# A graph network layer on one core: direct indices for step 0, the threshold search in four groups, node steps three iterations behind

## The chip, the core and the metric

One core of a Trainium2 chip runs the whole program. The metric is device time in microseconds (us), the median of several executions. The engines are TensorE (PE; its weight loads are PEld), VectorE (DVE), ScalarE (ACT), GpSimd (POOL) and SyncE (SP); each works through its own queue in order, and semaphores order them against each other.

## The reference

There are 100,000 nodes with 128 features and 50,000 edges sorted by destination; everything is float32.

```python
msg_in = concat([h[src], h[dst], w[:, None]], axis=1)
msg = relu(msg_in @ W1 + b1) @ W2 + b2
agg = segment_max(msg, dst, num_segments=n)      # 0 where a node has no edge
upd = relu(concat([h, agg], axis=1) @ U1 + c1) @ U2 + c2
x   = layernorm(x + upd)
```


## The kernel before

**Two kinds of steps.** Edges are worked in 98 edge steps of 512 (`EB`), nodes in 98 node steps of 1024 (`NB`, two halves b = 0 and 1). An edge step gathers 512 source and 512 destination rows (`gathers`, L438, eight indirect DMAs of 128 rows by GpSimd), turns them on TensorE (`transpose_edges`, L576; ScalarE copies them out as xdT and xsT, L690 and L691), forms the hidden layer (`message_hidden`, L592 to L595, with a small matmul for weight and bias first), its ReLU h on ScalarE (L695), the message (`messages`, L599), a running maximum over edges of equal destination (VectorE's scan in `running_max`, L933), adds b2 (`biased_max`, L710, giving aggb), and multiplies by the aggregate's half of U1 (`edge_share`, L608). `share_rows` (L701 to L705) copies that share with the destination's number to agu and writes it to a DRAM table, agu_d.

A node step loads its rows (`node_load`, L305) and, for each of its eight tiles, a window of 128 rows of agu_d (`window_loads`, L329 to L332: the starts are read from `win_i` into registers, four at a time, then four loads are issued). VectorE compares the windows' destination numbers with the node numbers (`match`, L943 and L946, giving the 0/1 matrix lm), TensorE turns the node rows (`transpose_nodes`, L585), multiplies by the other half of U1 and adds lm times window (`node_hidden`, L615 and L618), ScalarE takes the ReLU hn (`node_relu`, L719), TensorE multiplies by U2 (`node_updates`, L629 for the bias, L631), VectorE adds the residual and takes statistics (`residual`, L956 to L965), ScalarE the root (`root`, L723), and VectorE normalises (`normalise`, L972 and L975). SP stores the result (`store`).

**Order.** Every engine runs the same `iteration(i, u)`: iteration k holds edge step k and node step k - DELAY, with DELAY = 4, so there are 102 iterations: 4 with edges alone, 94 with both, 4 with nodes alone. The order of pieces in an iteration is written out by hand for each engine. On TensorE it is

```python
message_hidden(k); transpose_nodes(node, 1); node_hidden(node, 0); messages(k)
edge_share(k - 1); node_updates(node, 0); node_hidden(node, 1)
transpose_edges(k + 1); transpose_nodes(node + 1, 0); node_updates(node, 1)
```

A node step's windows hold rows of edge steps up to one past its own number, so `window_loads(s)` waits for the write of agu_d by step s + 1. SP issues, in an iteration, the window loads of the next node step, a node load, two small loads for the edge step two ahead (`aux_load`), and the store of an earlier node step. Four buffers of each kind are used in turn.

**Head.** The edge lists are loaded, a flag says whether they are sorted (they are; the branch that sorts is not taken), index tables are turned on TensorE (`turn_tables`) and copied (`table`), and ScalarE copies each step's indices from them (`gather_rows`, L673). Where the windows start is found by a threshold search on the sorted list: VectorE compares 896 thresholds with the block ends (`locate`, L889 to L902), TensorE gathers the blocks by matmul (`cuts`, L568, 56 matmuls), VectorE counts (`positions`, L909 to L913), SP sends the result through DRAM (L368 to L370) to get it on one partition, and VectorE clamps it (`windows`, L919 to L925). These stand in iterations 0, 1 (`cuts` ahead of message 1; `positions`) and 2.

Of the kernel before, what the change touches and what calls it, by code (L numbers as in the profile page):

```python
# [5 lines left out]
P = 128  # L6


def build(nc, x, src, dst, edge_weight, W1, b1, W2, b2, U1, c1, U2, c2, out):
# [14 lines left out]
    DELAY = 4  # L24
# [17 lines left out]
    SEEN = 2 * EB  # L42

    with ExitStack() as ctx:
# [39 lines left out]
        thr_i = sb("thr_i", [P, KQ, P], i32)  # L84
        thr = sb("thr", [P, KQ * P])
# [7 lines left out]
        bound_i, bound = sb("bound_i", [1, STEPS + 15, J], i32), sb("bound", [1, KN])  # L93
        pos = sb("pos", [1, KN])
        win = sb("win", [1, KN])
# [59 lines left out]

        padded = sem("padded")
# [23 lines left out]
        win_in = [[sem(f"win_in{k}_{h}") for h in range(2)] for k in range(R)]  # L180
        gi_ok = sem("gi_ok")
# [78 lines left out]
        def _(sp):  # L260
# [15 lines left out]

            sp.wait_ge(padded, 1)
# [12 lines left out]
            with sp.If(unsorted > 0):  # L290
                with sp.Fori(0, E // CW) as c:
                    sp.wait_ge(chunk_free, c + 1)
                    sp.dma_start(chunk[:, :], dst[ds(c * CW, CW)].rearrange("(a e) -> a e", a=1)
                                 .broadcast_to([P, CW])).then_inc(chunk_in, 16)
                sp.wait_ge(moved_out, 16 * 3 * CH * P)
                load_edges(*(t.rearrange("e a -> (e a)") for t in (src_d, dst_d, w_d)), sorted_in, sorted_in, sorted_in)
# [97 lines left out]
        def _(pool):  # L394
# [8 lines left out]
            pool.iota(thr_i[:, :, :], pattern=[[P, KQ], [P * KQ, P]], base=0, channel_multiplier=0)  # L403
            pool.iota(thrc_i[:, :], pattern=[[P, KQ]], base=0, channel_multiplier=P * KQ)
# [9 lines left out]
            with pool.If(unsorted > 0):  # L414
                for c in range(CH):
                    pool.iota(place_i[:, c * P:(c + 1) * P], pattern=[[1, P]], base=c * P * P,
                              channel_multiplier=P)
                pool.iota(chunk[:, :], pattern=[[1, CW]], base=0, channel_multiplier=0).then_inc(iota_ok, 1)
                pool.sem_inc(moved_free, 1)
                with pool.Fori(0, CH * P) as c:  # L420
                    pool.wait_ge(moved_ok, c + 1)
                    pool.nop(nofuse=True)
                    for k, t in ((1, src_d), (2, dst_d), (3, w_d)):
                        pool.indirect_dma_start(t[:, :], bass.IndirectOffsetOnAxis(ap=moved[:, 0:1], axis=0),
                                                moved[:, k:k + 1], None, bounds_check=E - 1, oob_is_err=False
                                                ).then_inc(moved_out, 16)
                    pool.wait_ge(moved_out, (c + 1) * 48)
                    pool.nop(nofuse=True)
                    pool.sem_inc(moved_free, 1)

            def gathers(i, u):
                pool.wait_ge(gi_ok, R * i + u + 1)
# [112 lines left out]
        def _(pe):  # L545
# [16 lines left out]
            def cuts():  # L562

                pe.wait_ge(where_ok, 1)
                for q in range(KQ):
                    bk = (pZn[0], pZn[1], pHn)[q // 3][:, (q % 3) * (P + 1):(q % 3 + 1) * (P + 1)]
                    for c in range(CH):
                        last = nc.tensor.matmul(bk, where[:, c, q * P:(q + 1) * P], du[:, c, :],  # L568
# [66 lines left out]
            def iteration(i, u):  # L635
                node, node_next = at(i, u, -DELAY), at(i, u, 1 - DELAY)
                edge_next, edge_past = at(i, u, 1), at(i, u, -1)
                if isinstance(i, int) and R * i + u == 1:
                    cuts()
# [18 lines left out]

            pe.wait_ge(tables_ok, 2)
# [8 lines left out]
        def _(act):  # L668
# [5 lines left out]

            act.wait_ge(consts_ok, 1)
# [49 lines left out]
            def iteration(i, u):  # L725
                node, node_next, node_past = at(i, u, -DELAY), at(i, u, 1 - DELAY), at(i, u, -DELAY - 1)
                edge_next, edge_past = at(i, u, 1), at(i, u, -1)
# [9 lines left out]
                if real(*edge_past):  # L737
                    if isinstance(i, int) and R * i + u == 1:
                        act.wait_ge(tables_ok, 3)
                    share_rows(*edge_past)  # L740
                if real(i, u):
                    biased_max(i, u)
                if real(*node):
                    node_relu(*node, 1)
                    root(*node, 0)
                if real(*edge_next):
# [21 lines left out]
        def _(dve):  # L768
# [45 lines left out]
            with dve.If(unsorted > 0):  # L814
# [41 lines left out]
                dve.wait_ge(sorted_in, 16 * 12)  # L856
# [9 lines left out]

            table(1, ends_t[:, 0, :], pXs)
# [5 lines left out]

            nc.vector.tensor_scalar(maskr[:, :, :].rearrange("r c l -> r (c l)"), lastf[:, :], NEG, None, ALU.mult)
            dve.wait_ge(edge_weight_in, 16 * 3)
            three_parts([wp[:, :, a, :] for a in range(3)], wrow[:, :, :])
            dve.nop(nofuse=True)
            dve.sem_inc(scratch_ok, 1)
# [6 lines left out]
            def locate():  # L885

                dve.wait_ge(iota_ok, 1)
                for t, t_i in ((thr[:, :], thr_i[:, :, :].rearrange("p q k -> p (q k)")), (thrc[:, :], thrc_i[:, :])):
                    link(nc.vector.tensor_scalar(t, t_i, float(SHIFTED * P), float(-SHIFT), ALU.is_ge, ALU.mult))  # L889
                    link(nc.vector.tensor_tensor(t, t, t_i, ALU.add))  # L890
# [3 lines left out]
                for c in range(CH):  # L894
                    link(nc.vector.tensor_scalar(where[:, c, :], thr[:, :], nextf[:, c:c + 1], None, ALU.is_le))
                    last = nc.vector.scalar_tensor_tensor(out=where[:, c, :], in0=thr[:, :], scalar=du[:, c, 0:1],
                                                          in1=where[:, c, :], op0=ALU.is_gt, op1=ALU.mult)
                last.then_inc(where_ok, 1)
# [3 lines left out]
                nc.vector.tensor_copy(bound[:, :], bound_i[:, :, :].rearrange("p t j -> p (t j)")[:, 0:KN])  # L902

            def positions():

                dve.wait_ge(cut_done, 1)
                for q in range(KQ):
                    bk, o = (pZn[0], pZn[1], pHn)[q // 3], (q % 3) * (P + 1)
                    link(nc.vector.tensor_scalar(below[:, :], bk[:, o:o + P], thrc[:, q:q + 1], None, ALU.is_lt,  # L909
                                                 ALU.add, accum_out=at_thr[:, q:q + 1]))  # L910
                    link(nc.vector.tensor_tensor(at_thr[:, q:q + 1], at_thr[:, q:q + 1], bk[:, o + P:o + P + 1],
                                                 ALU.add))
                nc.vector.tensor_scalar(at_thr[:, :], at_thr[:, :], float(-P), 0.0, ALU.add, ALU.max  # L913
                                        ).then_inc(pos_ok, 1)

            def windows():

                dve.wait_ge(pos_in, 16)
                link(nc.vector.tensor_scalar(bound[:, :], bound[:, :], float(ROWS - P), None, ALU.min))  # L919
                link(nc.vector.tensor_tensor(win[:, :], pos[:, :], bound[:, :], ALU.min))  # L920
                nc.vector.tensor_copy(win_i[:, :], win[:, :]).then_inc(win_ok, 1)
                blocks = STEPS * J + 1
                link(nc.vector.tensor_tensor(bound[:, 0:blocks], pos[:, 1:blocks + 1], win[:, 0:blocks], ALU.subtract))
                link(nc.vector.tensor_reduce(worst[:, :], bound[:, 0:blocks], mybir.AxisListType.X, ALU.max))
                nc.vector.tensor_scalar(flags[0:1, 1:2], worst[:, :], float(P), None, ALU.is_gt).then_inc(flag_ok, 1)  # L925
# [53 lines left out]
            def iteration(i, u):  # L979
# [3 lines left out]
                if isinstance(i, int) and R * i + u < 3:  # L983
                    (locate, positions, windows)[u]()
# [11 lines left out]

            run(dve, iteration)
# [22 lines left out]
```

## Time and profile before

| | |
|---|---|
| median of three runs | 1179.8 us (1179.67 to 1181.22) |
| profiled execution | 1181.45 us; span from first to last instruction 1179.6 us |
| TensorE busy | 1106.2 us, 94% of the span; mean granted clock 0.988 |
| VectorE, GpSimd, ScalarE busy | 80%, 66%, 50% |
| DMA | 248.36 MB, mean 211 GB/s |

The profile describes one execution. Busy times of engines overlap; the end of a matmul in it is modelled, its start is recorded. A wait is put down to what came last.

### The profile page before, as it was taken

The page shows a single profiled execution, that of the slowest core. Times are in us where ns is not written, and L with a number is a line of the kernel's source. Part 1 is how long each engine was busy: PE and PEld are TensorE (multiplying, and loading weights), DVE is VectorE, ACT ScalarE, POOL GpSimd, SP SyncE. Part 2 cuts the span into 40 slices and gives each one's busy share as a digit, 9 for nine tenths or more (in the row PEclk, how much of TensorE's full clock was granted, in tenths as well). Part 3 has the DMA queues.
Part 4 walks back from the last instruction along what each step waited for, and adds up shares of the span by engine and source line. Part 5 has one row for each costly group of instructions (what it writes and reads, how often), then busy time and mean ns, then how long its engine had stood idle before and what let it go on. Part 6 is the DMA issues. An engine that isn't in the chain of part 4 may idle for free.

```text
span 1179.6 us, 27771 instructions
## 1 busy us (share of the span) xinstructions
PE 1106.2 (94%) x6733; PEld 854.8 (72%) x6832; DVE 944.7 (80%) x3311; ACT 585.8 (50%) x1276; POOL 775.8 (66%) x799
## 2 busy tenths in 40 slices
PE   2579999999999999999999999999999999999972
PEld 1457777777777777777777777777777777777762
DVE  3468888888888888888888888888888888888884
ACT  1145555555555555555555555555555555555531
POOL 6777777777776676776777776766766767764000
PEclk9899999999999999999999999999999999999997
DMA  5158787878877877777878778778778787787551
GB/s 167 47 149 220 230 225 231 235 220 232 240 214 228 238 208 231 225 219 234 219 219 237 219 222 236 213 226 233 224 220 233 214 232 221 222 234 211 167 166 57
DMA packets 266765, 248.36 MB, mean 211 GB/s; under 512 B 37163, under 2 KB 204102, under 8 KB 266735
## 3 DMA queue, kind: packets, MB, share of 16 engines
q1 hardware_dynamic: 187789, 169.39, 49.7%
q0 software_dynamic: 25088, 51.43, 15.9%
q10 hardware_dynamic: 53858, 27.21, 8.0%
q8 instruction: 10, 0.16, 0.1%
q14 instruction: 20, 0.16, 0.0%
HBM read 169.50 MB, written 78.41 MB: 210 GB/s over the span
## 4 chain that ended last, share of the span: by engine, by line
PE 91%; DVE 3%; DMA 1%; issue 1%; ACT 1%; SPq 1%; POOL 0%; ACTq 0%; DVEq 0%
PE pZn L631 16%; PE pHn L618 14%; PE pHn L615 14%; PE pAU L608 7%; PE pM L599 7%; PE pXdH L593 7%; PE pXdH L595 7%; PE pXn L585 7%; PE pXs L576 4%; PE pXdH L576 4%; PE pXdH L592 2%; PE pZn L629 2%; PE pZn L568 1%; DMA agw<-agu_d 1%; DMA agu_d<-agu 0%
## 5 line engine op out<-in xcount | busy, mean ns | idle before, releaser
L438 POOL DMA_INDIRECT xs<-in_x_dram,gi x392 | 376.8, 961 | 182.5 <-issue 111.6
L438 POOL DMA_INDIRECT xd<-in_x_dram,gi x392 | 391.9, 1000 | 119.6 <-issue 118.0
L618 PEld LDWEIGHTS pHn<-lm,agw 128*128 128x128 f32 x1568 | 206.8, 192 | 94.1 <-issue 94.1
L975 DVE TENSOR_SCALAR on<-on,mv,rstd 128x128 f32<-128x128 f32 x784 | 226.7, 366 | 7.1
L719 ACT ACTIVATE hn<-pHn,c1c 128x512 f32<-128x512 f32 x196 | 134.7, 687 | 167.5 <-PE pHn L618 164.1
L631 PE MATMUL pZn<-u,hn 128*128 128x128 f32 x1568 | 206.6, 275 | 8.8 <-ACT hn L719 3.9
L631 PEld LDWEIGHTS pZn<-u,hn 128*128 128x128 f32 x1568 | 206.0, 192 | 7.2
L618 PE MATMUL pHn<-lm,agw 128*128 128x128 f32 x1568 | 207.5, 275 | 0.0
L615 PE MATMUL pHn<-xnT,u1a 128*128 128x512 f32 x392 | 201.3, 595 | 0.0
L956 DVE TENSOR_TENSOR on<-pZn,xn 128x512 f32<-128x512 f32 x196 | 134.8, 688 | 72.1 <-PE pZn L631 70.7
L933 DVE TENSOR_TENSOR_SCAN agg<-mk,agg,pM 128x512 f32<-128x512 bf16 x97 | 124.1, 1280 | 74.1 <-PE pM L599 74.1
L960 DVE BATCH_NORM_STATS2 stats<-on 128x6 f32<-128x128 f32 x784 | 171.0, 281 | 6.7
L695 ACT ACTIVATE h<-pXdH,b1c 128x512 f32<-128x512 f32 x98 | 67.3, 687 | 196.5 <-PE pXdH L595 194.7
L946 DVE TENSOR_TENSOR lm<-node_f,near 128x512 f32<-128x512 f32 x196 | 135.6, 692 | 6.7
L608 PEld LDWEIGHTS pAU<-u1b,aggb 128*128 128x128 f32 x784 | 102.9, 192 | 46.4 <-issue 46.4
L585 PEld LDWEIGHTS pXn<-ident,xn 128*128 128x128 f32 x784 | 95.2, 141 | 49.6 <-issue 49.6
L585 PE MATMUL pXn<-ident,xn 128*128 128x128 f32 x784 | 117.9, 273 | 0.0
L715 ACT COPY xnT<-pXn 128x512 f32<-128x512 f32 x196 | 115.2, 588 | 0.0
L701 ACT COPY agu<-pAU 128x512 f32<-128x512 f32 x98 | 57.3, 585 | 109.6 <-PE pAU L608 109.6
L599 PE MATMUL pM<-h,w 128*128 128x512 f32 x196 | 100.7, 596 | 3.1 <-ACT h L695 3.1
L608 PE MATMUL pAU<-u1b,aggb 128*128 128x128 f32 x784 | 103.3, 275 | 0.0
L593 PE MATMUL pXdH<-xdT,w1b 128*128 128x512 f32 x196 | 101.0, 597 | 1.5 <-ACT xdT L690 1.4
(102 smaller groups left out, 1085.3 us busy)
## 6 DMA issues: line engine op xcount, KB each, us to landing
agw<-agu_d SPq DMA_DIRECT2D x784, 64.5 KB
xn<-in_x_dram SPq DMA_DIRECT2D x98, 512.0 KB, 5.6
out_dram<-on SPq DMA_DIRECT2D x97, 512.0 KB
agu_d<-agu ACTq DMA_DIRECT2D x98, 258.0 KB
mk<-mask_d SPq DMA_DIRECT2D x98, 128.0 KB
xs<-in_x_dram,gi POOLq DMA_INDIRECT x392
xd<-in_x_dram,gi POOLq DMA_INDIRECT x392
w<-wpart_d SPq DMA_DIRECT2D x98, 9.0 KB
```

Source lines behind the costliest of these rows:

```text
L438: pool.indirect_dma_start(rows[:, u, j, :], None, x[:, :], bass.IndirectOffsetOnAxis(ap=gi[:, u, k, j:j + 1], axis=0)).then_inc(gathered[u ...
L585: last = nc.tensor.transpose(pXn[:, j * P:(j + 1) * P], xn[:, u, b * G + j, :], ident[:, :])
L593: nc.tensor.matmul(pXdH[:, :], w1b[:, :], xdT[:, :], start=False, stop=False)
L599: nc.tensor.matmul(pM[:, :], w2[:, :], h1[:, :], start=True, stop=True).then_inc(e_msg, 1)
L608: last = nc.tensor.matmul(pAU[:, j * P:(j + 1) * P], aggb[:, j * P:(j + 1) * P], u1b[:, :], start=True, stop=True)
L615: nc.tensor.matmul(pHn[:, :], u1a[:, :], xnT[:, b, :], start=True, stop=False)
L618: last = nc.tensor.matmul(pHn[:, :].rearrange("p (g j q) -> p j g q", j=G, q=P // G)[:, j], agw[:, u, b * G + j, 0:D], lm[:, b * G + j, :] ...
L631: last = nc.tensor.matmul(pZn[b][:, j * P:(j + 1) * P], hn[:, b, j * P:(j + 1) * P], u2[:, :], start=False, stop=(j == G - 1))
L946: nc.vector.tensor_tensor(lm[:, b * G:(b + 1) * G, :], node_f[:, b * G:(b + 1) * G, :], near[:, b, :].rearrange("p (g a) -> p g a", a=1).b ...
L956: nc.vector.tensor_tensor(z, pZn[b][:, :].rearrange("p (g d) -> p g d", g=G), xn[:, u, b * G:(b + 1) * G, :], ALU.add).then_inc(added, 1)
L960: last = nc.vector.bn_stats(stats[:, b, g, :], z[:, g, :])
L975: last = nc.vector.tensor_scalar(z[:, g, :], z[:, g, :], mv[:, b, g, 0:1], rstd[:, b, g:g + 1], ALU.subtract, ALU.mult)
```

## The change

It sets DELAY to 3, moves `edge_share` and `share_rows` into the iteration of their own edge step, splits the threshold search into four groups of 256, 256, 256 and 128 thresholds whose pieces are spread over the first iterations, and loads the row numbers of edge step 0 straight from the edge lists. `locate` now stands ahead of VectorE's iterations, `cuts(0)` ahead of everything but the table transposes on TensorE. The split of the edge weights and the mask come ahead of the tables.

```diff
-    DELAY = 4
+    DELAY = 3
+    CUTS = ((0, 1), (2, 3), (4, 5), (6,))
...
@@ SP @@
             def iteration(i, u):
-                if isinstance(i, int) and R * i + u == 2:
-                    sp.wait_ge(pos_ok, 1)
-                    sp.dma_start(pos_d.rearrange("(p q) -> p q", q=KQ), at_thr[:, :]).then_inc(pos_out, 16)
-                    sp.wait_ge(pos_out, 16)
-                    sp.dma_start(pos[0:1, :], pos_d.rearrange("(a k) -> a k", a=1)).then_inc(pos_in, 16)
+                if isinstance(i, int) and 1 <= R * i + u <= len(CUTS):
+                    g = R * i + u - 1
+                    q0, q1 = CUTS[g][0], CUTS[g][-1] + 1
+                    sp.wait_ge(pos_ok, g + 1)
+                    sp.dma_start(pos_d[q0 * P:q1 * P].rearrange("(q p) -> p q", p=P), at_thr[:, q0:q1],
+                                 allow_slow_non_contiguous=True).then_inc(pos_out, 16)
+                    sp.wait_ge(pos_out, 16 * (g + 1))
+                    sp.dma_start(pos[0:1, q0 * P:q1 * P], pos_d[q0 * P:q1 * P].rearrange("(a k) -> a k", a=1)
+                                 ).then_inc(pos_in, 16)
...
+                    if isinstance(i, int) and R * i + u == HEAD * R - 1:
+                        sp.wait_ge(win_ok, len(CUTS))
...
@@ GpSimd @@
+            pool.wait_ge(gi_in, 32)
             def gathers(i, u):
-                pool.wait_ge(gi_ok, R * i + u + 1)
+                if reused(i) or u > 0:
+                    pool.wait_ge(gi_ok, R * i + u)
...
@@ TensorE @@
-            def cuts():
-                pe.wait_ge(where_ok, 1)
-                for q in range(KQ):
+            def cuts(g):
+                pe.wait_ge(where_ok, g + 1)
+                if g > 1:
+                    pe.wait_ge(pos_ok, g - 1)
+                for q in CUTS[g]:
...
-                if isinstance(i, int) and R * i + u == 1:
-                    cuts()
...
                     messages(i, u)
-                if real(*edge_past):
-                    edge_share(*edge_past)
                 if real(*node):
+                    if isinstance(i, int) and R * i + u == DELAY:
+                        pe.wait_ge(pos_ok, len(CUTS))
                     node_updates(*node, 0)
                     node_hidden(*node, 1)
+                if real(i, u):
+                    edge_share(i, u)
                 if real(*edge_next):
                     transpose_edges(*edge_next)
+                if isinstance(i, int) and R * i + u < len(CUTS) - 1:
+                    cuts(R * i + u + 1)
...
+            cuts(0)
             pe.wait_ge(tables_ok, 2)
             transpose_edges(0, 0)
...
@@ ScalarE @@
+            for k, a in ((0, src), (1, dst)):
+                act.dma_start(gi[:, 0, k, :], a[0:EB].rearrange("(g p) -> p g", p=P),
+                              allow_slow_non_contiguous=True).then_inc(gi_in, 16)
...
-            for u in range(R):
+            for u in range(1, R):
                 gather_rows(0, u)
...
-                if real(*edge_past):
-                    share_rows(*edge_past)
                 if real(i, u):
                     biased_max(i, u)
                 if real(*node):
                     node_relu(*node, 1)
                     root(*node, 0)
+                if real(i, u):
+                    share_rows(i, u)
                 if real(*edge_next):
                     edge_rows_T(*edge_next)
...
@@ VectorE, iteration @@
                     running_max(i, u)
-                if isinstance(i, int) and R * i + u < 3:
-                    (locate, positions, windows)[u]()
+                if isinstance(i, int) and 1 <= R * i + u <= len(CUTS):
+                    windows(R * i + u - 1)
+                if isinstance(i, int) and R * i + u < len(CUTS):
+                    positions(R * i + u)
...
+            locate()
             run(dve, iteration)
```

In `locate` the comparisons run group by group on the integer thresholds, of which only the last 128 are shifted; `positions(g)` and `windows(g)` work on a group's columns, and the clamp is one instruction instead of three. The check of the window widths (`worst`) stays once, after the last group.

## Rows read from the trace of the kernel before

**Rows 1.** busy time, from the profile's page: us, share of the span, instructions
```profile
PE 1106.2 (94%) x6733; PEld 854.8 (72%) x6832; DVE 944.7 (80%) x3311; ACT 585.8 (50%) x1276; POOL 775.8 (66%) x799
```

**Rows 2.** four stretches: busy us by engine, granted clock, DMA share, GB/s
```profile
45.00:50.00 5.00, 5.00 (x28) 5.00 (x29) 1.45 (x4) 0.00 (x0) 3.95 (x4) 0.61 0.13 39
...
50.00:53.00 3.00, 3.00 (x29) 3.00 (x28) 0.00 (x0) 0.00 (x0) 2.22 (x3) 1.00 0.18 49
...
605.26:605.76 0.50, 0.50 (x6) 0.46 (x6) 0.50 (x1) 0.26 (x1) 0.22 (x1) 1.00 0.01 3
...
1123.00:1150.00 27.00, 21.65 (x137) 17.55 (x137) 22.13 (x92) 7.58 (x18) 0.00 (x0) 0.94 0.55 154
```

**Rows 3.** the chain that ended last, head and loop: start, us, what
```profile
12.96 1.23 POOL xs L438
...
21.99 2.83 DMA xd<-in_x_dram,gi
...
44.98 7.51 PE pZn L568 x48
...
75.72 1.02 PE pXdH L593 x2
...
86.81 0.22 PE pXdH L592
...
1112.38 0.22 PE pXdH L592
```

**Rows 4.** the same chain in the tail
```profile
1119.00 5.66 DMA agu_d<-agu
...
1126.17 0.35 SPq L332
...
1127.88 2.88 DMA agw<-agu_d
...
1141.06 0.24 DVE near L943
```

**Rows 5.** timeline of one middle iteration: start, us, engine, line, instructions, wait before
```profile
588.28 0.38 PE L592 MATMUL pXdH<-w,wc 128*128 128x512 bf16 x1
...
591.51 1.05 PE L618 MATMUL pHn<-lm,agw 128*128 128x128 f32 x8
...
592.61 0.69 ACT L719 ACTIVATE hn<-pHn,c1c 128x512 f32<-128x512 f32 x1 [0.84 <-PE pHn L618]
...
593.26 1.05 PE L608 MATMUL pAU<-u1b,aggb 128*128 128x128 f32 x8
...
593.47 1.28 DVE L933 TENSOR_TENSOR_SCAN agg<-mk,agg,pM 128x512 f32<-128x512 bf16 x1 [0.54 <-PE pM L599]
...
594.36 0.59 ACT L701 COPY agu<-pAU 128x512 f32<-128x512 f32 x1 [1.06 <-PE pAU L608]
...
595.20 0.42 ACTq L705 DMA_DIRECT2D agu_d<-agu  x1
```

**Rows 6.** timeline of TensorE in the tail
```profile
1120.05 1.05 PE L618 MATMUL pHn<-lm,agw 128*128 128x128 f32 x8
...
1122.11 1.05 PE L631 MATMUL pZn<-u,hn 128*128 128x128 f32 x8 [0.57 <-ACT hn L719]
```

**Rows 7.** timeline, one step's window loads and the match that reads them
```profile
601.76 5.41 SPq L332 DMA_DIRECT2D agw<-agu_d  x8
...
608.72 0.27 DVE L943 TENSOR_SCALAR near<-agw,base_f 128x4 f32<-128x4 f32 x1
```

**Rows 8.** GpSimd's groups from 36 to 48 us: busy us, mean ns, idle
```profile
L438 POOL DMA_INDIRECT xd<-in_x_dram,gi x4 | 6.0, 1499 | 1.2 <-issue 1.2
```

**Rows 9.** DMA queues, from the page: packets, MB, share of 16 engines
```profile
q10 hardware_dynamic: 53858, 27.21, 8.0%
```

**Rows 10.** timeline of edge-only iteration 2: its L592 and its scan
```profile
60.70 0.38 PE L592 MATMUL pXdH<-w,wc 128*128 128x512 bf16 x1 [1.71 <-ACT xdT L690]
...
64.74 1.28 DVE L933 TENSOR_TENSOR_SCAN agg<-mk,agg,pM 128x512 f32<-128x512 bf16 x1 [2.05 <-PE pM L599]
```

More of the change, by code:

```diff
@@ L92, in build @@
         below = sb("below", [P, P])
[L93 removed]
+        bound_i = sb("bound_i", [1, STEPS + 15, J], i32)
         pos = sb("pos", [1, KN])
[L95 removed]
+        gap = sb("gap", [1, KN])
         win_i = sb("win_i", [1, KN], i32)
@@ L275, in load_edges, with first_indices @@
                 load_list(wrow[:, :, :].bitcast(i32), weight, E, weight_done)
+            def first_indices(src, dst, done):
+                for k, a in ((0, src), (1, dst)):
+                    sp.dma_start(gi[:, 0, k, :], a[0:EB].rearrange("(g p) -> p g", p=P),
+                                 allow_slow_non_contiguous=True).then_inc(done, 16)
             sp.wait_ge(padded, 1)
@@ L673, in gather_rows @@
                 nc.scalar.copy(gi[:, u, :, :], ends_t[:, :, ds((R * i + u) * G, G)]).then_inc(gi_ok, 1)
+            for k, a in ((0, src), (1, dst)):
+                act.dma_start(gi[:, 0, k, :], a[0:EB].rearrange("(g p) -> p g", p=P),
+                              allow_slow_non_contiguous=True).then_inc(gi_in, 16)
             act.wait_ge(consts_ok, 1)
@@ L745, in iteration @@
                     root(*node, 0)
+                if real(i, u):
+                    if isinstance(i, int) and R * i + u == 0:
+                        act.wait_ge(tables_ok, 3)
+                    share_rows(i, u)
                 if real(*edge_next):
@@ L865, in table @@
                 nc.vector.tensor_copy(t, bk[:, 0:CH * P]).then_inc(tables_ok, 1)
+            nc.vector.tensor_scalar(maskr[:, :, :].rearrange("r c l -> r (c l)"), lastf[:, :], NEG, None, ALU.mult)
+            dve.wait_ge(edge_weight_in, 16 * 3)
+            three_parts([wp[:, :, a, :] for a in range(3)], wrow[:, :, :])
+            dve.nop(nofuse=True)
+            dve.sem_inc(scratch_ok, 1)
             table(1, ends_t[:, 0, :], pXs)
@@ L893, in locate @@
                 link(nc.vector.tensor_copy(nextf[:, :], ints[:, 2, :, P - 1]))
[L894 to L898, printed above, removed]
+                for g in CUTS:
+                    ks = slice(g[0] * P, (g[-1] + 1) * P)
+                    for c in range(CH):
+                        link(nc.vector.tensor_scalar(where[:, c, ks], thr_i[:, ks], nextf[:, c:c + 1], None, ALU.is_le))
+                        last = nc.vector.scalar_tensor_tensor(out=where[:, c, ks], in0=thr_i[:, ks],
+                                                              scalar=du[:, c, 0:1], in1=where[:, c, ks],
+                                                              op0=ALU.is_gt, op1=ALU.mult)
+                    last.then_inc(where_ok, 1)
                 nc.vector.tensor_copy(node_f[:, :, :], node_i[:, :, :])
@@ L901, in locate, with positions @@
                 link(nc.vector.memset(base_f[:, STEPS - 1:STEPS], float(N - NB)))
[L902 to L909, printed above, removed]
+            def positions(g):
+                dve.wait_ge(cut_done, g + 1)
+                for q in CUTS[g]:
+                    bk = cut_columns(q)
+                    link(nc.vector.tensor_scalar(below[:, :], bk[:, 0:P], thrc[:, q:q + 1], None, ALU.is_lt,
@@ L914, in positions, with windows @@
+                nc.vector.tensor_scalar(at_thr[:, q0:q1], at_thr[:, q0:q1], float(-P), 0.0, ALU.add, ALU.max
                                         ).then_inc(pos_ok, 1)
[L916 to L925, printed above, removed]
+            def windows(g):
+                dve.wait_ge(pos_in, 16 * (g + 1))
+                ks = slice(CUTS[g][0] * P, (CUTS[g][-1] + 1) * P)
+                link(nc.vector.scalar_tensor_tensor(out=win_i[:, ks], in0=pos[:, ks], scalar=float(ROWS - P),
+                                                    in1=bound_i[:, :, :].rearrange("p t j -> p (t j)")[:, ks],
+                                                    op0=ALU.min, op1=ALU.min))
+                dve.nop(nofuse=True)
+                dve.sem_inc(win_ok, 1)
+                if g == len(CUTS) - 1:
+                    blocks = STEPS * J + 1
+                    link(nc.vector.tensor_tensor(gap[:, 0:blocks], pos[:, 1:blocks + 1], win_i[:, 0:blocks],
+                                                 ALU.subtract))
+                    link(nc.vector.tensor_reduce(worst[:, :], gap[:, 0:blocks], mybir.AxisListType.X, ALU.max))
+                    nc.vector.tensor_scalar(flags[0:1, 1:2], worst[:, :], float(P), None, ALU.is_gt
+                                            ).then_inc(flag_ok, 1)
```

49 lines of the change are left out of this document (26 added, 23 removed).

## The prediction, made before the changed kernel ran

> **What bounds the kernel now.** I read the busy line first: TensorE is busy for 94% of the span and nothing else is over 80% [rows 1]. The table by stretches says where this does not hold: between 1123 and 1150 us TensorE works 21.7 of 27 us [rows 2]. The chain that ended last gives three stages. In the middle TensorE sets the pace: the first L592 (message_hidden) of the repeating part and the last lie 1025.57 us apart for 92 iterations, 11.147 us each [rows 3]. Before it lies a head of four edge-only iterations, after it a tail of four node-only ones, and both are waits, not work. The head hangs on the first gather at 12.96, on the landing of step 0's rows at 24.82, and on the threshold matmuls from 44.98, which hold back message 1; the first iteration with both kinds of work starts at 75.50 (its L593 at 75.72 less L592's 0.22) [rows 3]. The tail hangs on one transfer after another: the share rows' write to DRAM, 5.66 us, then window loads [rows 4].
>
> I call T the start of an iteration's L592 and give places in it as +x. In a middle iteration (T = 588.28) node_hidden's gathered part starts at +3.23, the ReLU hn at +4.33, edge_share at +4.98, the scan at +5.19, the copy of agu at +6.08, the write of agu_d at +6.92 [rows 5].
>
> **The delay of three, in the middle.** No matmul is added; the order changes. node_updates(0) now comes right after messages, where edge_share stood. It needs hn, which ScalarE makes from node_hidden(0). hn ends 1.79 us after L618 starts (1.10 + 0.69); messages cover only 1.75 of it (591.51 to 593.26) [rows 5]. The tail shows the pair where TensorE does wait: L618 at 1120.05, the L631 that needs its hn at 1122.11, 2.06 apart [rows 6]. With messages as full cover L631 would start 1.75 + 0.22 (L629's step, [rows 3]) = 1.97 after. The difference, 0.09 us, is idle TensorE in each of 95 iterations: 8.5 us lost. Bounds: 0, if full cover is enough after all; 0.25, if L629 also refills the array (0.39 long where it waits, against a step of 0.22).
>
> edge_share moves to +7.93 (4.98 + 0.09 + 1.11 node_updates + 1.75 node_hidden). It needs its own iteration's scan (5.19 + 1.28) and biased maximum (0.72), done at +7.25: 0.7 us of cover, so it costs nothing unless the scan slips. Its copy follows at +9.03 (share end 8.98) and the agu_d write at +9.87, by the 0.84 from copy to write [rows 5]. In ScalarE's queue stand behind the copy the 0.4 us DMA issue and then xdT, which the next message needs. At 1.31 from the copy to ScalarE's next work, xdT is done at 9.03 + 1.31 + 0.59 = +10.93; TensorE asks at about +11.13. That cover is 0.2 us thin; gone, each 0.1 late is 0.1 lost.
>
> The longer path is agu_d to window to match. From an agu_d write to its first window load it is 6.56 for the write at 595.20 [rows 5, 7], 7.17 in the tail [rows 4]; 6.3 is the median of the 97 pairs. Half a window's four loads take 1.7 to issue (1126.17 to 1127.88) and land 2.88 later in the tail [rows 4]. In the middle the loads from 601.76 met a match at 608.72 that waited for nothing, so they land within 5.2 [rows 7]; 3.5 us after their start the queues are 1% busy [rows 2], so I take 2. Half 0 then arrives at 9.87 + 6.3 + 1.7 + 2 - 11.24 = +8.6, just as VectorE, through scan and residual, is ready for it (+8.6). VectorE can take it as late as +9.7 before its next scan slips, +10.0 before TensorE feels it. I put 0.5 us in all on steps that miss this.
>
> **Head.** Step 0's indices now come by two element-wise loads on ScalarE's queue, not from the tables. GpSimd's iotas end at about 8; with the reading of the sorted flag, gathers begin at about 9.0 instead of 12.96, 10.0 us a step. VectorE's threshold search moves from 34.8 to about 20, beside the gathers of step 1; beside it now, four gathers took 1.50 us each [rows 8] where they otherwise take 0.94, so it costs GpSimd some 3.3 us wherever it lies. Step 3 lands at 9.0 + 40 + 3.3 + 1.9 + 0.6 = 54.8: early enough, as follows.
>
> The two loads are 1024 elements of four bytes beside the dst lists, for which VectorE waits first. ScalarE's queue had 53,858 packets in 8.0% of 16 engines' span, 28 ns each [rows 9]: 1024 packets hold each engine 1.8 us. The dst lists are late by 0 (if the engines have room) to 3.6 (if small packets take twice the mean); I take half of 1.8, 0.9. The Trainium skill ("DMA: Bandwidth & Descriptors", "Rules for kernel authors") speaks against such loads: a strided last dimension is lowered to one descriptor per element, and should be rearranged. If by it the whole 1.8 fell on the dst lists, the sum would be 0.9 worse.
>
> VectorE: weight split and mask move ahead of the tables (3.3 us), so the third table ends at 19.4 and the first group's comparisons at 23.7, with fewer columns in each (the old 896-column pair took 1.79 a chunk, scaled 0.60). With the 0.9: 24.6. cuts(0) is now the FIRST of these on TensorE, ahead of step 0's transposes, whose rows arrive at 21.8. It is 16 matmuls. From 45 to 50 the granted clock was 0.61 and 28 ran, from 50 to 53 it was 1.00 and 29 ran [rows 2]: 0.105 us each at 2.4 GHz, 0.214 at 1.2. TensorE comes from an idle stretch again; I take 1.2 GHz: 3.4 us, end 28.0. Transposes and xdT take 2.0: step 0's message starts at 30.0.
>
> Edge-only iterations are a chain: from L592 to the scan's start 4.04 [rows 10], scan 1.28, maximum and hand-over 0.83, so share at +6.15; share 0.89, transposes 0.87, 16 cuts 1.7: 9.6. Iterations 1 and 2 start at 39.6 and 49.3, iteration 3 (8 cuts, node transposes) at 58.4. There node_updates waits for the fourth pos_ok. On VectorE stand ahead of that scan 3 (1.28), windows(2) (0.5) and positions(3) (0.8), so TensorE, and all queued behind node_updates, stands 2.8 us. SP makes each group's round trip (2.3 us write plus read) ahead of window loads 0 to 2; the first land between 55.9 and 59.6, covered. Iteration 4 starts at 58.4 + 11.15 + 2.8 = 72.4, against 75.5: gain 3.1. Bounds: 69.9 with free index loads and cuts at 2.4 GHz; 76.8 with 3.6 for the loads and iteration 0 at 1.2 GHz.
>
> **Tail and sum.** At iteration 4 one node step more is done than before. L592 of iteration 97 lies at 1112.2; it becomes 1112.2 - 3.1 + 93 x 0.09 + 0.5 = 1118.0. Its agu_d write follows at 1127.9, the match of node 96 in the 11.8 us that the tail takes from write to match (1119.00 to 1127.88 + 2.88 [rows 4]): 1139.7. That match is at 1141.06 now [rows 4], and what lies behind it, 38.5 us, stays: node 97, the last stores, and 15 us after the last normalisation. So the shorter tail gives back less than the roughly 9 us of a node step: its last agu_d write becomes what sets the end. Gain 1.4; with the middle's latency (10.0) 3.2; I take 2. Span 1179.6 to 1177.6. The profiled execution took 1181.45, 1.85 more than its span, and the runs' median is 1179.8, so the difference goes to the median: 1177.8.
>
> **Rivals.**
> *No bubble:* node_updates follows messages without a gap and 8.5 us stay: 1169.3. For it: 0.09 is less than the 0.16 by which a group's end on the page (593.26 + 1.05) lies behind the next start. Against it: 1120.05 to 1122.11 is start to start.
> *The window loop binds, slower:* from scan to agu_d write 4.65 (the scan holds the residual, that the root, and the root the copy in ScalarE's queue); write to load; 1.7; landing; then match, normalise, residual, match, normalise, 6.7. It must fit into two iterations, 22.47, so write-to-load plus landing may be 9.4. The middle has 6.3 + 2 = 8.3, the tail 7.17 + 2.88 = 10.05. At the tail's numbers the loop takes 23.1, 11.56 an iteration, 30 us lost: 1208; in a third of the steps, 1188.
> *The head is not earlier:* iteration 4 at 76 by the upper bounds, the rest the same: 1181 to 1182.
>
> **How the numbers follow.** My forecast 0.5, its own range 1173 to 1182; no bubble 0.17; window loop 0.17; head 0.16. The range 1168 to 1187 leaves out the heavier part of the loop and little else. The three runs spread 1.5 us, so about 0.2% (2.4 us) can be told from no change. Under 1177.4: 0.23 of the forecast and the 0.17, 0.40. Over 1182.2: 0.02, 0.08 of the head and 0.16 of the loop, 0.26. Within: 0.34.
>
> **What would show it.** Idle TensorE of some 0.09 us before L629 or L631, ended by hn, and an iteration of 11.24. Gathers from 9.0; the first comparisons done at 24 to 25; one wait of 2 to 3 us for positions before node_updates; iteration 4 at 72.4; agu_d written at +9.9; VectorE's near waiting for windows by under 1 us. I am wrong if TensorE waits for xdT or aggb in every iteration, if the iteration stays at 11.15, or if node 96's match is not what the last agu_d write sets.

## Result and profile after

The changed kernel takes 1214.48 us (median of 4 runs, 1210.68 to 1221.07), the kernel before 1180.51: ratio 1.0293, 95% interval 1.0245 to 1.0341. It is 2.9% slower; the prediction said 1177.8 and at most 1187. The profiled execution is the slowest of the four (1221.07, span 1219.1 against 1179.6).

I cut the span at iterations 4 (the first with node steps in the kernel before), 8 (about where the repeating part begins) and 97 (the last with edges), by the start of L620, the line that was L593.

| us | before | after | difference |
|---|---|---|---|
| to iteration 4 | 75.72 | 91.23 | +15.5 |
| 4 to 8 | 44.58 | 54.45 | +9.9 |
| 8 to 97 | 992.13 | 1012.55 | +20.4 |
| 97 to the end | 67.17 | 60.87 | -6.3 |

First the page's busy line and two of its rows. TensorE still sets the pace (against [rows 1]); ScalarE's DMA queue has 1056 packets more, in no more time [rows 9]; and VectorE now waits for windows, 89.6 us in all.

```profile
PE 1132.3 (93%) x6733; PEld 848.0 (70%) x6832; DVE 950.9 (78%) x3338; ACT 587.6 (48%) x1275; POOL 779.4 (64%) x799
...
q10 hardware_dynamic: 54914, 27.21, 7.9%
...
L987 DVE TENSOR_SCALAR near<-agw,base_f 128x4 f32<-128x4 f32 x196 | 50.9, 260 | 90.9 <-DMA agw<-agu_d 89.6
```

**The head.** The chain from 30 to 125 us (start, us, what) answers to [rows 3]. Where the kernel before had gathers and one long block of matmuls, it now has writes to DRAM: positions twice, 8 and 10 us, and a share write of 10.43. The share product of iteration 0 (L635) takes 2.08 us, at a granted clock of 0.50.

```profile
36.63 2.08 PE pAU L635 x8
...
40.41 2.63 PE pZn L595 x16
...
51.83 10.43 DMA agu_d<-agu
...
70.89 8.06 DMA pos_d<-at_thr
...
87.87 9.74 DMA pos_d<-at_thr
97.63 1.44 DMA pos<-pos_d
```

SyncE's queue, 30 to 100 us (total, times, longest): four waits for these writes, 34.2 us, with window loads queued behind.

```profile
SPq L389 <- DMA pos_d<-at_thr: 34.2, 4, 9.4
```

From the timeline: the first write is issued at 37.07 and the next instruction of the queue follows at 45.23; the first windows go out at 64.50; TensorE waits 10.84 us for the last positions. That wait goes back to the same queue: the write of the third group is issued at 70.89, behind eight window loads; its positions reach VectorE at 82.01, after 8.14 us of waiting, and VectorE works on the last group (`positions(3)`) only behind them. Iteration 4 is late as well, 14.7 us long, as VectorE stands behind the last group's way through DRAM (issued at 87.87, back at 99.07) and then checks the widths (to 101.64): TensorE waits 3.29 us for xdT at the start of iteration 5.

```profile
37.07 0.39 SPq L386 DMA_DIRECT2D pos_d<-at_thr  x1
45.23 0.24 SPq L389 DMA_DIRECT2D pos<-pos_d  x1
...
64.50 5.44 SPq L348 DMA_DIRECT2D agw<-agu_d  x8
...
83.38 0.61 PE L656 MATMUL pZn<-c,ones 128*128 128x512 bf16 x1 [10.84 <-DVE at_thr L951]
...
105.71 0.38 PE L619 MATMUL pXdH<-w,wc 128*128 128x512 bf16 x1 [3.29 <-ACT xdT L723]
```

**The middle.** One iteration, against [rows 5]: node_updates (L656) starts 1.02 us after messages (L626), which cover 0.86. In the unrolled iterations at the end the step is 0.95 (the same two lines at 1150.89 and 1151.84).

```profile
605.57 1.02 PE L626 MATMUL pM<-h,w 128*128 128x512 f32 x2
605.77 0.69 ACT L752 ACTIVATE hn<-pHn,c1c 128x512 f32<-128x512 f32 x1 [0.84 <-PE pHn L645]
606.59 0.39 PE L656 MATMUL pZn<-c,ones 128*128 128x512 bf16 x1
...
1150.89 1.02 PE L626 MATMUL pM<-h,w 128*128 128x512 f32 x2
...
1151.84 0.39 PE L656 MATMUL pZn<-c,ones 128*128 128x512 bf16 x1
```

Iterations take 11.315 us (before 11.146), at the end 11.24. Some take 11.6 to 13.0: these slips sum to 5.5 us. The chain of the longest, 13.02 us from 190.95 to 203.97, shows the loop by which they come: share write 3.99, the step's eight loads behind it, the landing of the last 6.03, the match, and then the scan.

```profile
178.05 3.99 DMA agu_d<-agu
...
190.05 6.03 DMA agw<-agu_d
196.10 0.29 DVE near L987
...
198.26 1.28 DVE agg L977
```

### The profile page after: what moved, and what is told of

The parts are those of the page before. It is cut to its first block, busy times and chain, and to the rows that moved or that the text cites. A ratio compares the mean times of both kernels' runs of the same rounds, so it can differ in the third digit from the quotient of the medians.

```text
span 1219.1 us, 27770 instructions
## 1 busy us (share of the span) xinstructions
PE 1132.3 (93%) x6733; PEld 848.0 (70%) x6832; DVE 950.9 (78%) x3338; ACT 587.6 (48%) x1275; POOL 779.4 (64%) x799
## 4 chain that ended last, share of the span: by engine, by line
PE 73%; DMA 9%; DVE 6%; SPq 6%; issue 3%; ACT 2%; DVEq 0%; ACTq 0%
PE pZn L658 12%; PE pHn L645 11%; PE pHn L642 11%; PE pAU L635 6%; PE pXdH L622 6%; PE pM L626 6%; PE pXn L612 6%; PE pXdH L620 6%; DMA agu_d<-agu 4%; DMA agw<-agu_d 3%; PE pXs L603 3%; PE pXdH L603 3%; SPq L348 3%; PE pZn L656 2%; SPq L345 2%
## 5 line engine op out<-in xcount | busy, mean ns | idle before, releaser
L464 POOL DMA_INDIRECT xs<-in_x_dram,gi x392 | 386.9, 987 | 224.8 <-ACT gi L703 117.6
L464 POOL DMA_INDIRECT xd<-in_x_dram,gi x392 | 385.4, 983 | 119.5 <-issue 118.6
L1019 DVE TENSOR_SCALAR on<-on,mv,rstd 128x128 f32<-128x128 f32 x784 | 221.0, 367 | 7.1
L658 PE MATMUL pZn<-u,hn 128*128 128x128 f32 x1568 | 209.2, 277 | 9.8 <-ACT hn L752 4.9
L658 PEld LDWEIGHTS pZn<-u,hn 128*128 128x128 f32 x1568 | 209.4, 194 | 6.3
L743 ACT ACTIVATE aggb<-agg,b2c 128x512 f32<-128x512 f32 x98 | 70.8, 723 | 164.6 <-DVE agg L977 159.9
L987 DVE TENSOR_SCALAR near<-agw,base_f 128x4 f32<-128x4 f32 x196 | 50.9, 260 | 90.9 <-DMA agw<-agu_d 89.6
L635 PE MATMUL pAU<-u1b,aggb 128*128 128x128 f32 x784 | 106.5, 280 | 10.8 <-ACT aggb L743 10.8
L635 PEld LDWEIGHTS pAU<-u1b,aggb 128*128 128x128 f32 x784 | 97.0, 195 | 14.6 <-ACT aggb L743 14.6
L626 PE MATMUL pM<-h,w 128*128 128x512 f32 x196 | 101.5, 600 | 2.3 <-ACT h L728 2.3
```

Of the source, the lines that this page charges most:

```text
L464: pool.indirect_dma_start(rows[:, u, j, :], None, x[:, :], bass.IndirectOffsetOnAxis(ap=gi[:, u, k, j:j + 1], axis=0)).then_inc(gathered[u ...
L626: nc.tensor.matmul(pM[:, :], w2[:, :], h1[:, :], start=True, stop=True).then_inc(e_msg, 1)
L635: last = nc.tensor.matmul(pAU[:, j * P:(j + 1) * P], aggb[:, j * P:(j + 1) * P], u1b[:, :], start=True, stop=True)
L658: last = nc.tensor.matmul(pZn[b][:, j * P:(j + 1) * P], hn[:, b, j * P:(j + 1) * P], u2[:, :], start=False, stop=(j == G - 1))
L1019: last = nc.vector.tensor_scalar(z[:, g, :], z[:, g, :], mv[:, b, g, 0:1], rstd[:, b, g:g + 1], ALU.subtract, ALU.mult)
```

## Experiments

My theory after the comparison: three losses, which are the positions' write of one number per piece, the hn bubble with a second wait behind it, and slips. The rival: a head that is long for the cuts and the half clock, and a loop that windows hold. All medians stand against runs of the kernel before on the same chip (1179.98 to 1180.52). "Period" is the median iteration of the middle; slips are what lies above it.

| run | median us | iteration 4 at | iteration 8 at | period | slips |
|---|---|---|---|---|---|
| after | 1214.48 | 91.23 | 145.68 | 11.32 | 5.5 |
| e1_rows | 1207.30 | 79.58 | 131.65 | 11.32 | 4.9 |
| e2_fill | 1221.22 | 90.76 | 143.31 | 11.38 | 2.8 |
| e3_wait | 1217.56 | 89.45 | 141.31 | 11.32 | 5.2 |
| e4_delay4 | 1207.78 | 75.44 | 135.03 | 11.31 | 0 |
| e6_node | 1203.07 | 90.19 | 139.14 | 11.15 | 5.6 |
| e7_spread | 1199.86 | 78.19 | 125.82 | 11.32 | 5.9 |
| e8_onchip | 1196.39 | 78.59 | 124.53 | 11.32 | 5.9 |
| e9_both | 1181.14 | 79.09 | 124.38 | 11.15 | 3.0 |
| e10_delay4 | 1177.15 | 74.85 | 120.37 | 11.15 | 0 |
| e11_own | 1202.69 | 84.71 | 129.68 | 11.32 | 0 |
| e12_table | 1177.55 | 75.26 | 120.55 | 11.15 | 0 |
| e13_own_node | 1187.06 | 85.50 | 130.09 | 11.15 | 0 |
| e14_past | 1169.15 | 64.28 | 108.95 | 11.15 | 0 |

### e1_rows: positions written in pairs

Threshold g*256 + 2p + q for partition p (GpSimd's iotas that make the thresholds change with it), so that its two results are neighbours in DRAM.

```diff
-pos_d[q0 * P:q1 * P].rearrange("(q p) -> p q", p=P), at_thr[:, q0:q1]
+pos_d[q0 * P:q1 * P].rearrange("(p q) -> p q", p=P), at_thr[:, q0:q1]
```

> The changed kernel with one thing undone: the thresholds are laid out so that a partition's results of a group stand side by side in DRAM, and the positions of a group are written as rows of two numbers (256 of them as 128 pieces) again, in place of one piece per number. Theory A (the piecewise write of the positions, 8 to 10 us a group in the changed kernel, holds SyncE's queue and so the first windows): iteration 4 starts near 75 us in place of 91, TensorE's wait for the last positions (12.4 us) is gone, and the time falls by 18 to 25 us, to 1190 to 1196. Theory B (the head is late for its half clock and for the cuts that four iterations carry, the write only fills time that is lost anyway): iteration 4 at 86 or later and 1208 to 1214. The loop keeps its 11.315 us per iteration under both.

1207.30, 7 us less, where theory A asked for 18 to 25. SyncE's timeline says why: a pair write takes 3.8 us from issue to the next instruction (3.5 and 4.9 in the next two groups), but the last group has one number per partition, 128 single pieces, and takes 10.4.

```profile
37.22 0.35 SPq L386 DMA_DIRECT2D pos_d<-at_thr  x1
41.01 0.23 SPq L389 DMA_DIRECT2D pos<-pos_d  x1
...
76.51 0.33 SPq L386 DMA_DIRECT2D pos_d<-at_thr  x1
86.89 0.26 SPq L389 DMA_DIRECT2D pos<-pos_d  x1
```

So the write is at fault, but 128 pieces of one number cost as much as 256 (8.1 to 9.8 in the changed kernel), and 128 pairs less than half: the count does not set the price.

### e2_fill and e3_wait: two attempts at the bubble

```diff
 messages(i, u)
+transpose_edges(*edge_next, (0,))
 node_updates(*node, 0)
...
 edge_share(i, u)
-transpose_edges(*edge_next)
+transpose_edges(*edge_next, (1,))
```

Part 0 is the four transposes of xs, part 1 the four of xd.

> The changed kernel with four of the eight transposes of the next step's rows moved up, from behind the share product to between the messages and the first node update. Theory A (TensorE stands still there until ScalarE's hn is there, 0.169 us longer per iteration than in the kernel before): the iteration goes from 11.315 back to 11.15 us, 89 times, and the time falls by 13 to 16 us, to 1198 to 1201. Theory B (the loop is held by the windows or by VectorE, the bubble only moves): the iteration stays at 11.3 and the time within 3 us of 1214. Only the wait's second part stays (the register value behind it): iteration at 11.22 and 1206.

1221.22: slower, a miss for both theories' numbers. The timeline shows the bubble gone (L605 to L659 in 0.44) and a new one at L622: the xs transposes had also been the time in which ScalarE copied the share and issued its write, ahead of xdT.

```profile
603.83 0.60 PE L605 MATMUL pXs<-ident,xs 128*128 128x128 f32 x4
604.27 0.38 PE L659 MATMUL pZn<-c,ones 128*128 128x512 bf16 x1
...
609.68 0.59 ACT L729 COPY xdT<-pXdH 128x512 f32<-128x512 f32 x1 [0.70 <-ACT agu L742]
...
610.32 0.39 PE L622 MATMUL pXdH<-w,wc 128*128 128x512 bf16 x1 [0.16 <-ACT xdT L729]
```

```diff
-pe.wait_ge(hn_ok, n + 1)
 pe.wait_ge(added, n - 1)
+pe.wait_ge(hn_ok, n + 1)
```

> The changed kernel with two waits of a node update swapped: first the one for the residual of two updates ago (long fulfilled, its value computed in the loop), then the one for ScalarE's hn. Theory A (the work of the second wait, 51 ns and 32 ns in the trace, stands behind the late hn and is added to the bubble): the iteration goes from 11.315 to 11.24 us as in the last five iterations, where the value is a constant, and the time falls by 6 to 7 us, to 1207 to 1209. Theory B (the second wait runs beside the first, and the loop differs from the last iterations for another reason): iteration 11.31 and 1212 to 1216.

Period unchanged, and the time, 1217.56, is above what either theory said: in the loop the order of the two waits is not the cause, and that part of my theory falls. The step from messages to node_updates stays 1.03. But the unrolled iterations, where the wait for hn now stands last, have the longer step too (11.32 in place of 11.24).

```profile
600.52 1.02 PE L626 MATMUL pM<-h,w 128*128 128x512 f32 x2
601.55 0.38 PE L656 MATMUL pZn<-c,ones 128*128 128x512 bf16 x1
```

### e4_delay4: node steps four behind again

`DELAY = 4`, all else as changed.

> The changed kernel with node steps four iterations behind again; the own iteration of the share product, the direct indices and the four groups stay. Theory A (late positions and the bubble make the loss; three iterations of distance cost some 5.5 us of slips in the loop, where VectorE waits for windows): no wait for windows and no slips in the loop, the iteration still 11.315, the first node step one iteration later but less of a wait for the positions, one more iteration of node steps at the end: 1206 to 1216. Theory B (the distance of three is what the whole loop is lost on): iteration 11.15 and 1190 to 1198.

1207.78, theory A: no slip at all, period 11.31. The slips belong to the distance of three, the bubble does not.

### e6_node: another filler

```diff
-transpose_nodes(*node, 1)
 node_hidden(*node, 0)
 messages(i, u)
+transpose_nodes(*node, 1)
 node_updates(*node, 0)
...
-node_rows_T(*node, 1)
 node_relu(*node, 0)
+node_rows_T(*node, 1)
```

> The changed kernel with another filler in the bubble: the four transposes of the second half of the node rows stand between the messages and the first node update instead of ahead of the first node_hidden, and ScalarE makes hn ahead of the copy of these rows. The share product and what ScalarE does behind it stay where they are. Theory A (there are two limits 0.1 us apart: TensorE's wait for hn, and ScalarE's share copy, DMA issue and xdT copy, which the filler of the run before pushed later): the iteration goes from 11.315 to 11.15 us, the slips stay at about 5 us in all, and the time falls by 12 to 15 us, to 1199 to 1203. Theory B (the hn bubble is not what the iteration is long on, as the run before seemed to say): iteration 11.3 or more and 1212 or more.

1203.07, period 11.15 as in the kernel before: theory A. TensorE goes through without a gap.

```profile
604.10 1.02 PE L626 MATMUL pM<-h,w 128*128 128x512 f32 x2
604.96 0.60 PE L612 MATMUL pXn<-ident,xn 128*128 128x128 f32 x4
605.39 0.38 PE L656 MATMUL pZn<-c,ones 128*128 128x512 bf16 x1
```

### e7_spread: the same pieces, 64 bytes apart

`pos_d` has the shape (KN, 16) and each number goes to column 0; the read takes column 0.

> The changed kernel with the positions written one number per piece as before, but 64 bytes apart in DRAM, and read back so. Theory A (the write costs by the piece: 256 pieces of four bytes, and the 128 of the last group, take 8 to 10 us wherever they go): the write stays at 8 to 10 us, the read, 1.4 us in one piece, comes to several us, iteration 4 starts at 91 or later and the time is 1214 to 1225. Theory B (pieces that go side by side into the same short stretch of DRAM follow one another, about half a microsecond each: 16 numbers in 64 bytes 8 us, 8 pairs 3.5 to 4.9 us, some two rows of seven 2.3 us): the write falls to 2 to 4 us and iteration 4 starts by 84.

1199.86, theory B. The first group's 256 pieces now take 1.6 us in place of 8.2. The next two groups take 2.7 and 4.1, the last, of 128 pieces, 5.4; that rise is not explained.

```profile
37.43 0.39 SPq L386 DMA_DIRECT2D pos_d<-at_thr  x1
39.04 0.61 SPq L390 DMA_DIRECT2D pos<-pos_d  x1
...
74.86 0.34 SPq L386 DMA_DIRECT2D pos_d<-at_thr  x1
80.28 0.51 SPq L390 DMA_DIRECT2D pos<-pos_d  x1
```

### e8_onchip and e9_both: positions without DRAM

```diff
+def position_row(g):
+    pe.wait_ge(pos_ok, g + 1)
+    for k, q in enumerate(CUTS[g]):
+        last = nc.tensor.transpose(pZn[g % 2][0:1, k * P:(k + 1) * P], at_thr[:, q:q + 1], ident[:, :])
+    last.then_inc(pos_in, 1)
...
-sp.dma_start(pos_d[q0 * P:q1 * P].rearrange("(q p) -> p q", p=P), at_thr[:, q0:q1],
...
-sp.dma_start(pos[0:1, q0 * P:q1 * P], pos_d[q0 * P:q1 * P].rearrange("(a k) -> a k", a=1)
...
+link(nc.vector.tensor_copy(pos[:, ks], pZn[g % 2][0:1, 0:len(CUTS[g]) * P]))
```

TensorE makes the row of group g ahead of cuts(g + 1), that of the last group in iteration 3. VectorE's `windows(g)` follows `positions(g)` at once, and the check of the widths moves to the end of iteration 4.

> The changed kernel without the positions' way through DRAM: seven transposes of one column each on TensorE put the positions of a group into one row of PSUM, from which VectorE makes the window starts; the check of the gaps is made at the end of iteration 4. Theory A (SyncE's waits for the write and the read are the head's loss): no wait of SyncE on positions, iteration 4 starts at 74 to 78 in place of 91, iteration 8 at 119 to 124 in place of 146, and the time falls by 20 to 27 us, to 1188 to 1195. Theory B (the first windows are late for another reason, the rows of agu_d that they read or the cuts at half clock): iteration 4 not before 82, 1205 or more. The loop stays at 11.315 under both.

> The two changes of the runs labelled for the node transposes and for the positions on the chip together. If both theories A hold, the head ends as before (iteration 8 near 120), the iteration is 11.15 us, five microseconds of slips stay and the tail is 6 us shorter than in the kernel before: 1173 to 1180, level with the kernel before or up to 0.6% faster. If the slips grow when the loop is shorter, since VectorE then waits for windows more often: 1180 to 1190.

e8: 1196.39, 18 us less, iteration 4 at 78.59: theory A, if a little short of its numbers. Most of the 18 is the write alone: e7, which leaves the rest as it was, gave 14.6. e9, with e6's filler: 1181.14, ratio 1.0014 (0.9991 to 1.0038), a wide 1173.77 to 1187.93 over 10 runs, just above the 1173 to 1180 expected: the slips are still there, no larger (3.0 in the profiled execution).

### e10_delay4 and e12_table

e10 is e9 with `DELAY = 4`; e12 is e10 with step 0's gathers taking their indices from the table again.

> The run with the positions on the chip and the node transposes in the bubble, with node steps four iterations behind in place of three. Theory A (the slips are what a distance of three costs: the rows of agu_d land 4 to 6 us after their issue, the eight window loads take 5.4 us to issue behind that, and VectorE waits where the sum is late): no slips, iteration 11.15 us throughout, iteration 8 at 117 to 121, the tail some 4 us longer than with three: 1171 to 1177, and a spread of a few tenths of a microsecond in place of fourteen. Theory B (the slips come from VectorE or ScalarE work of the own share, whatever the distance): slips as before and 1178 to 1186.

> The run with positions on the chip, node transposes in the bubble and a distance of four, with the direct indices undone: step 0 gathers with the indices from the table again, as all other steps do. Theory A (step 0's message needs the gathered rows some 4 us after the search is ready in either case): the first gather starts near 13 us in place of 9.3, its rows land near 25, the first message runs behind the first group of cuts as before, and the time is within 2 us of the run with direct indices. Theory B (the gathers are what the first message waits for): the first message 3 to 4 us later and the time 3 to 4 us longer.

e10: 1177.15, ratio 0.9974 (0.9965 to 0.9983), no slips, theory A at the upper end of its numbers; the spread falls to 3.1 us, not to tenths. e12: 1177.55, theory A, though its first gather comes at 15.49 and not near 13. The direct indices are worth 0.4 us here, within what can be told from nothing: the first message runs behind cuts(0), not behind the gathers.

### e11_own and e13_own_node: one part of the change in the kernel before

e11 moves the share alone; e13 adds the filler of e6.

```diff
 messages(i, u)
-edge_share(*edge_past)
 node_updates(*node, 0)
 node_hidden(*node, 1)
+edge_share(i, u)
```

> The kernel before with one part of the change alone: the share product, its copy and its write in their own iteration; node steps four behind, the search and the indices as before. Theory A (the own share alone makes the bubble): iteration 11.315 us against 11.146 over the 89 middle iterations, +15 us, without slips, the head as before, the tail 2 to 3 us shorter: 1190 to 1194. Theory B (bubble and distance of three belong together): iteration 11.15, 1177 to 1181.

> The kernel before with the own share of the run before it and the node transposes as filler of the bubble; head as in the kernel before. Theory A (two edits undo each other's only cost in the loop): iteration 11.15 us as in the kernel before, tail 3 to 5 us shorter for the share that no later iteration has to make: 1175 to 1178. Theory B: the filler does not carry over to a distance of four, 1185 or more.

The loop does what theory A said (11.32, and 11.15 with the filler), but both totals miss theory A: iteration 4 comes 9 us late (9.8 in e13) though nothing of the search was moved. (e13's 1187.06 lies where its theory B had it, but not for B's reason: the filler does carry over.) Edge-only iterations take 10.3 us in place of 7.4. In each, TensorE waits 2.13 us for aggb, and the share that follows takes 2.08. The table by stretches has the granted clock as the third last column: 0.50 in that share, 0.84 from 52 to 84, where the kernel before held 1.00 from 53 to 75.

```profile
59.64 2.08 PE L608 MATMUL pAU<-u1b,aggb 128*128 128x128 f32 x8 [2.13 <-ACT aggb L710]
...
59.60:61.70 2.10, 2.06 (x9) 2.06 (x10) 1.82 (x13) 0.00 (x0) 1.64 (x2) 0.50 0.24 62
52.00:84.00 32.00, 21.75 (x88) 14.75 (x87) 13.43 (x35) 8.85 (x19) 24.38 (x26) 0.84 0.43 98
```

The kernel before, the same table:

```profile
53.00:75.00 22.00, 15.56 (x76) 9.50 (x75) 11.79 (x31) 8.50 (x19) 16.82 (x18) 1.00 0.38 94
```

### e14_past: the share one iteration behind again

e10 with edge_share and share_rows back on `edge_past` and the node steps in their old order; the early search in four groups, the positions on the chip and the direct indices stay.

> The run with positions on the chip and node steps four behind, with the share product one iteration behind again and the node steps in their old order; of the change there stay the direct indices, the early search in four groups and its short code. Theory A (in the first iterations, which have no node steps, the own share waits for the scan and for ScalarE with nothing to cover it, some 2.9 us each; in the run with the own share alone they took 10.3 us in place of 7.4): iteration 4 starts near 66 in place of 75, the iteration is 11.15 us, the tail 67 in place of 63: 1170 to 1174. Theory B (these iterations are long for the cuts and the half clock, the own share is hidden behind them): iteration 4 at 73 or later, with the longer tail 1178 to 1182.

1169.15, ratio 0.9907 (0.9891 to 0.9924): 0.9% faster than the kernel before and 45 us faster than the changed one. Iteration 4 starts at 64.28, 10.6 earlier than in e10, and the granted clock of the head is 1.00, where e10 has 0.85 (its stretch second). Theory A, and a little below its range of times. The wait for aggb stands in all four of e10's edge-only iterations, 8.6 us together, and three of its four shares run at half clock; no run parts the two.

```profile
30.00:64.00 34.00, 24.83 (x133) 16.39 (x135) 17.40 (x53) 12.27 (x28) 25.77 (x28) 1.00 0.34 89
```

```profile
30.00:75.00 45.00, 32.61 (x145) 23.34 (x146) 18.09 (x55) 13.83 (x31) 34.03 (x37) 0.85 0.41 99
```

What holds iteration 4 in e14 is the gathers: GpSimd runs the 40 of steps 0 to 4 one behind another from 9.30 to 60.63, and TensorE waits 1.76 us for the rows of the last. First the end of the chain (start, us, what), then TensorE's timeline.

```profile
59.69 2.46 DMA xd<-in_x_dram,gi
62.20 0.66 PE pXs L600 x4
```

```profile
62.20 0.66 PE L600 MATMUL pXs<-ident,xs 128*128 128x128 f32 x4 [1.76 <-DMA xd<-in_x_dram,gi]
```

## Why the prediction was wrong

Taken off one after another, by medians (e9's runs spread over 14 us, so the two differences with e9 are good to a few us), the losses are: positions through DRAM 18.1 us (after to e8), the bubble 15.2 (e8 to e9), the distance of three 4.0 (e9 to e10), the own share in iterations without node steps, less its shorter tail, 8.0 (e10 to e14): 45.3 together. What then stays of the change, the early search and the direct indices, gains 11.4 us on the kernel before, as much as iteration 4 starts earlier (64.28 for 75.72); the net is the 34 us lost.

**The step that failed** is "SP makes each group's round trip (2.3 us write plus read) ahead of window loads 0 to 2; the first land between 55.9 and 59.6, covered." 2.3 us was the price of the old write, seven neighbouring numbers per partition; the new one takes single numbers and took 8.1 to 9.8. So the round trips were not covered: the first windows went out at 64.50, and the third group's positions came so late that the wait for the last ones was 10.8 in place of 2.8. Iteration 4 came at 91.0 (its L619) in place of 72.4; of these 18.6 us, 5.1 were there when iteration 3 began (63.5 for 58.4, see below), 13.5 came in it. I had put the Trainium skill's rule ("DMA: Bandwidth & Descriptors", "Rules for kernel authors": one descriptor per element for a strided last dimension) beside the index loads, where it cost little (the dst lists landed at 5.67 against 5.41), and not beside this write, whose diff has the same form. The trace agrees that such a write is one to avoid; but the count of pieces is not what set its time, since e7 writes as many in 1.6 us.

**Edge-only iterations** were to take 9.6 us; the first two took 12.8 and 11.35. The chain is the one described, but share, transposes and cuts ran at about half clock in part (0.50 in iteration 0's share, whose next matmul starts 1.87 us after it, for 0.89; 0.67 over the cuts behind it). I had taken 1.2 GHz for cuts(0) alone.

**The bubble** was found in place, cause and sign, and mis-sized: 0.09 predicted, 0.095 in the unrolled iterations, 0.169 in the 89 of the loop, 15.0 us in place of 8.5. In the loop the weight load follows the end of hn by 0.12 us, at the end by 0.05; I had read the pair from the unrolled tail [rows 6]. What the 0.07 goes to was not settled: the order of the waits alone does not explain it, since swapping them left the loop as it was and made the last iterations as long (e3). The rival "no bubble" falls.

**The window loop** was put at 0.5 us and cost 5.5 in slips. It does not bind in each iteration, as the rival had it, but in a few.

**What held:** first gather 9.27 (9.0 predicted), cuts(0) at 24.56 (24.6, in part by luck: the lists were late by 0.3 and not 0.9, and the comparisons took 0.7 longer), message 0 at 30.08 (30.0), the thin cover of xdT (e2 broke it), and the way from message_hidden 97 to the end, 61.1 us (59.6; 67.4 before). That the earlier gathers bring a gain is open: e12 puts them at 0.4 us in e10, where the edge-only iterations are long for another reason; in e14, the run with the gain, the gathers set the start of iteration 4. With the indices from the table the first would come some 6 us later (15.49 in e12 for 9.30), and most of that would be lost again, an estimate from these rows. By that estimate the 11.4 us need the early search and the early gathers together; no run parts them.

## What to carry to other kernels

Price a transfer whose access pattern changes from a row of the new pattern, however far, not from its old row; and if a few hundred numbers only have to get from a column into a row, TensorE's transposes do it without a queue. Before moving work to "its own" iteration, check the iterations that have nothing else to cover it, not only the full ones. A bubble's filler has a second job where it stands: look at what another engine does in that time before moving it (e2 against e6).

## What the runs showed of the hardware

Writes of single four-byte numbers: 256 side by side in DRAM took 8.1 to 9.8 us in the changed kernel, 128 side by side 9.8 (10.4 in e1, 8.0 in e4), 128 pairs 3.5 to 4.9, and numbers 64 bytes apart 1.6, 2.7 and 4.1 for 256 and 5.4 for 128. That fits pieces of one short stretch following one another at some half microsecond each (16 in 64 bytes: 8 us; 8 pairs: 4), an estimate from these rows, which does not give the rise to 5.4; no run had another spacing. The share write issued while such a write was under way took 10.43 us, in e1, beside a write of pairs, 5.68. That the one slows the other is not shown: the share write at 117.13, with no positions under way, took 8.54.
